# Attention aggregation of a graph kernel: the head sum as three pairwise adds, masks in blocks of five tiles, another load and store order, and projections padded to 125 rows

## The edit

The one reduction over eight rows becomes three adds of halves: 4 rows to 4, 2 to 2, and 1 to 1. Each add of a tile is issued one tile later than the one before it, so the mask matmuls and the copies out run four tiles behind the projections instead of two. Masks are built for five tiles at once instead of two. The two projection matmuls contract over 125 rows instead of 96; rows 96 to 124 of both operands are set to zero once. The store of a chunk's results is queued one chunk later.

```diff
-        xT = pair("xT", [D, COLS])
+        xT = pair("xT", [P, COLS])
...
-                if not first(c):
-                    store(c - 1, 1 - b)
+                if not first(c, 1):
+                    store(c - 2, b)
...
-            def add_heads(c, b, j):
+            for b in range(2):
+                nc.vector.memset(xT[b][D:P, :], 0.0).then_inc(blank, 1)
+
+            def halve(c, b, j):
                 q = place(b, j)
                 wait(dve, src_prod, c * ET + (j + 1))
                 wait(dve, dst_prod, c * ET + (j + 1))
+                nc.vector.tensor_tensor(prod[q][:, 0:H, :], prod[q][:, 0:H, :], prod[q][:, H:2 * H, :],
+                                        ALU.add).then_inc(halved, 1)
+
+            def quarter(c, b, j):
+                q = place(b, j)
+                wait(dve, halved, c * ET + (j + 1))
+                nc.vector.tensor_tensor(prod[q][:, 0:2, :], prod[q][:, 0:2, :], prod[q][:, 2:H, :],
+                                        ALU.add).then_inc(quartered, 1)
+
+            def last_pair(c, b, j):
+                q = place(b, j)
+                wait(dve, quartered, c * ET + (j + 1))
                 wait(dve, sums_done, c * ET + (j - 3))
-                nc.vector.tensor_reduce(part[q][:, :], prod[q][:, :, :].rearrange("p k f -> p f k"),
-                                        AX.X, ALU.add).then_inc(part_ready, 1)
+                nc.vector.tensor_tensor(part[q][:, :], prod[q][:, 0, :], prod[q][:, 1, :],
+                                        ALU.add).then_inc(part_ready, 1)
...
                     wait(dve, part_ready, c * ET + (j - 3))
                     nc.vector.tensor_tensor(prod[q][:, 0:H, :], src_v[s][0:P, 0:V].rearrange("p (h f) -> p h f", h=H),
                                             bc(alpha[b][:, 0:H, j].unsqueeze(2), [P, H, D]), ALU.mult).then_inc(src_prod, 1)
-                    if j or not first(c):
-                        add_heads(*earlier(c, b, j, 1))
+                    if j >= 1 or not first(c):
+                        halve(*earlier(c, b, j, 1))
+                    if j >= 2 or not first(c):
+                        quarter(*earlier(c, b, j, 2))
+                    if j >= 3 or not first(c):
+                        last_pair(*earlier(c, b, j, 3))
                     if j == 0:
                         wait(dve, row_loaded[b], i * 16 + 16)
                         wait(dve, sums_done, (c - 1) * ET)
-                    if j % 2 == 0:
+                    if j % MASKS == 0:
                         masks(c, b, j)
...
-                    if j >= 2 or not first(c):
-                        run_sums(*earlier(c, b, j, 2))
+                    if j >= LAG or not first(c):
+                        run_sums(*earlier(c, b, j, LAG))
...
-        K.w = [sb(f"w_heads{l}", (D, HD)) for l in range(LAYERS)]
+        K.w = [sb(f"w_heads{l}", (P, HD)) for l in range(LAYERS)]
```

More of the change, by code:

```diff
@@ L180, in _ @@
             for l in range(LAYERS):
-                load(K.w[l][:, :], A["L0_gnn_W"][l, :, :])
+                load(K.w[l][0:D, :], A["L0_gnn_W"][l, :, :])
                 for s, name in enumerate(("L0_gnn_att_src", "L0_gnn_att_dst")):
@@ L218, in _ @@
             nc.vector.memset(K.prev_last[:, :], -1.0).then_inc(made, 1)
-            dve.wait_ge(made, 2)
+            for l in range(LAYERS):
+                nc.vector.memset(K.w[l][D:P, :], 0.0).then_inc(made, 1)
+            dve.wait_ge(made, 2 + LAYERS)
             dve.wait_ge(ids_in, n_loads[ids_in])
@@ L252, in _ @@
                 for k, s in ((0, 0), (1, 1), (2, 0)):
-                    go.step(nc.vector.tensor_tensor(prod[:, :], K.w[l][:, :], att[l][s][:, :], ALU.mult))
+                    go.step(nc.vector.tensor_tensor(prod[:, :], K.w[l][0:D, :], att[l][s][:, :], ALU.mult))
                     go.step(nc.vector.tensor_reduce(K.w_att[l][:, k * H:(k + 1) * H],
                                                     prod[:, :].rearrange("p (h d) -> p h d", h=H), AX.X, ALU.add))
-                go.step(nc.vector.tensor_scalar(K.w[l][:, :], K.w[l][:, :], 1.0 / H, None, ALU.mult))
-                go.step(nc.vector.tensor_reduce(K.w_bar[l][:, :], K.w[l][:, :].rearrange("p (h d) -> p d h", h=H),
+                go.step(nc.vector.tensor_scalar(K.w[l][0:D, :], K.w[l][0:D, :], 1.0 / H, None, ALU.mult))
+                go.step(nc.vector.tensor_reduce(K.w_bar[l][:, :], K.w[l][0:D, :].rearrange("p (h d) -> p d h", h=H),
                                                 AX.X, ALU.add))
@@ L724, in aggregate @@
     V = H * D
+    LAG, MASKS = 4, ET // 2
     with Stage(nc, f"aggr{l}") as st:
         sb, pair, bank, sem, sems = st.sb, st.pair, st.bank, st.sem, st.sems
-        xT = pair("xT", [D, COLS])
+        xT = pair("xT", [P, COLS])
         dst_row = pair("dst_row", [P, ET, P], i32)
@@ L744, in aggregate @@
         pool_go, index_ready, blank, sp_go = (sem(n) for n in ("pool_go", "index_ready", "blank", "sp_go"))
+        halved, quartered = sem("halved"), sem("quartered")
         block = st.enter_context(nc.Block())
@@ L756, in body @@
                 sp.sem_inc(sp_go, 1)
-                sp.dma_start(xT[b][:, :], K.pairT[l][c]).then_inc(loaded[b], 16)
-                wait(sp, masks_ready, (c - 1) * (ET // 2))
+                sp.dma_start(xT[b][0:D, :], K.pairT[l][c]).then_inc(loaded[b], 16)
+                wait(sp, masks_ready, (c - 1) * (ET // MASKS))
                 sp.sem_inc(sp_go, 1)
@@ L761, in body @@
                              bc(K.dst_rows[c].unsqueeze(0), [P, EDGES_C])).then_inc(row_loaded[b], 16)
-                if not first(c):
-                    store(c - 1, 1 - b)
+                if not first(c, 1):
+                    store(c - 2, b)
             over_chunks(sp, body)
+            store(CHUNKS - 2, 0)
             store(CHUNKS - 1, 1)
@@ L804, in add_heads @@
                 wait(dve, dst_prod, c * ET + (j + 1))
+                nc.vector.tensor_tensor(prod[q][:, 0:H, :], prod[q][:, 0:H, :], prod[q][:, H:2 * H, :],
[8 more added lines that the diff above has]
+                wait(dve, quartered, c * ET + (j + 1))
                 wait(dve, sums_done, c * ET + (j - 3))
-                nc.vector.tensor_reduce(part[q][:, :], prod[q][:, :, :].rearrange("p k f -> p f k"),
-                                        AX.X, ALU.add).then_inc(part_ready, 1)
+                nc.vector.tensor_tensor(part[q][:, :], prod[q][:, 0, :], prod[q][:, 1, :],
+                                        ALU.add).then_inc(part_ready, 1)
             def masks(c, b, j):
[L811 to L815, removed]
+                rows, at = dst_row[b][:, j:j + MASKS, :], bass.ds(c * ET + j, MASKS)
+                nc.vector.tensor_tensor(same[b][:, j:j + MASKS, :], rows,
+                                        bc(K.dst_f[:, at].unsqueeze(2), [P, MASKS, P]), ALU.is_equal)
+                nc.vector.tensor_tensor(carry[b][:, j:j + MASKS, :], rows,
+                                        bc(K.prev_last[:, at].unsqueeze(2), [P, MASKS, P]), ALU.is_equal).then_inc(masks_ready, 1)
             def body(c, b, i):
@@ L832, in body @@
                         wait(dve, sums_done, (c - 1) * ET)
-                    if j % 2 == 0:
+                    if j % MASKS == 0:
                         masks(c, b, j)
-            dve.wait_ge(blank, 1)
+            dve.wait_ge(blank, 3)
             over_chunks(dve, body)
-            add_heads(CHUNKS - 1, 1, ET - 1)
+            halve(CHUNKS - 1, 1, ET - 1)
+            for j in (ET - 2, ET - 1):
+                quarter(CHUNKS - 1, 1, j)
+            for j in (ET - 3, ET - 2, ET - 1):
+                last_pair(CHUNKS - 1, 1, j)
         @block.scalar
@@ L853, in body @@
                     wait(act, dst_done, c * ET + (j + 1))
-                    wait(act, part_ready, c * ET + (j - 3))
+                    wait(act, halved, c * ET + (j - 3))
                     for h in range(H):
@@ L858, in body @@
                     last.then_inc(dst_prod, 1)
-                    if j >= 2 or not first(c):
-                        out(*earlier(c, b, j, 2), i)
-            act.wait_ge(blank, 1)
+                    if j >= LAG or not first(c):
+                        out(*earlier(c, b, j, LAG), i)
+            act.wait_ge(blank, 3)
             over_chunks(act, body)
-            for j in (ET - 2, ET - 1):
+            for j in range(ET - LAG, ET):
                 out(CHUNKS - 1, 1, j, None)
@@ L870, in run_sums @@
                 s, q = j % 2, place(b, j)
-                if j % 2 == 0:
-                    wait(pe, masks_ready, c * (ET // 2) + (j // 2 + 1))
+                if j % MASKS == 0:
+                    wait(pe, masks_ready, c * (ET // MASKS) + (j // MASKS + 1))
                 wait(pe, part_ready, c * ET + (j + 1))
@@ L890, in body @@
                                      start=True, stop=True).then_inc(dst_done, 1)
-                    if j >= 2 or not first(c):
-                        run_sums(*earlier(c, b, j, 2))
-            pe.wait_ge(blank, 1)
```

(5 more changed lines are left out.)

## The program it belongs to

```python
h = (x @ W).reshape(N, H, D)                     # H = 4 heads, D = 96
...
alpha = p / (denom[dst] + 1e-16)
msg = h[src] * alpha[:, :, None]
out = jax.ops.segment_sum(msg, dst, num_segments=N)
return out.mean(axis=1) + b
```

## Baseline

| what | before |
|---|---|
| median of three runs | 3469.97 us |
| the profiled execution | 3467.2 us |
| its span in the trace | 3465.4 us |
| TensorE matmul busy | 2314.8 us (67%) |
| VectorE busy | 2321.4 us (67%) |
| GpSimd busy | 2037.9 us (59%) |
| ScalarE busy | 1400.1 us (40%) |

### Profiler output for the unedited kernel

How to read it: one execution, slowest core, us unless ns; L and a number is a source line. 1 busy time by engine, 2 the same in 40 slices (tenths; PEclk the granted TensorE clock), 3 DMA queues, 4 the chain that set the end, 5 groups by cost and what they waited for, 6 DMA issues and landing times. The chain is left out here.

```text
span 3465.4 us, 48155 instructions
## 1 busy us (share of the span) xinstructions
PE 2314.8 (67%) x12174; PEld 1725.8 (50%) x12174; DVE 2321.4 (67%) x5135; ACT 1400.1 (40%) x3837; POOL 2037.9 (59%) x1589
## 2 busy tenths in 40 slices
PE   0557655646888864877774588886544543899885
PEld 0456555533545443877764354544422222676763
DVE  3555665567999975221224799997667675888882
ACT  0223222213555530443432355553055563665662
POOL 2777777703666632756550266664188882488887
PEclk9766666657999988676765799998966665888896
DMA  2566766612444458999993243334878786778761
GB/s 59 145 179 182 197 186 177 187 55 70 113 113 113 113 126 207 256 287 272 282 272 123 68 114 111 109 109 113 212 179 199 190 202 156 192 183 191 177 153 34
DMA packets 197822, 555.00 MB, mean 160 GB/s; under 512 B 109455, under 2 KB 116848, under 8 KB 178546
## 3 DMA queue, kind: packets, MB, share of 16 engines
q1 hardware_dynamic: 105998, 490.25, 52.1%
q0 software_dynamic: 89600, 62.77, 9.2%
q10 hardware_dynamic: 2148, 1.08, 0.1%
HBM read 347.28 MB, written 211.20 MB: 161 GB/s over the span
## 5 line engine op out<-in xcount | busy, mean ns | idle before, releaser
L784 POOL DMA_INDIRECT out_rows<-aggr_out_row,aggr_index x400 | 534.4, 1336 | 375.2 <-issue 248.6
L806 DVE TENSOR_REDUCE aggr_part<-aggr_prod 125x96 f32<-125x768 f32 x400 | 584.4, 1461 | 0.1
L856 ACT ACTIVATE aggr_prod<-aggr_dst_v,aggr_alpha_c 125x96 f32<-125x96 f32 x1600 | 413.3, 341 | 398.9 <-PE aggr_dst_v L889 346.6
L454 POOL DMA_INDIRECT first_pairs<-in_x,first_index x400 | 484.3, 1211 | 134.9 <-issue 116.7
L886 PE MATMUL aggr_src_v<-all_w_heads,aggr_xT 96*125 96x384 f32 x800 | 340.1, 507 | 16.7 <-DMA aggr_xT<-pairT 16.7
L1181 POOL DMA_INDIRECT nodes_src_row<-out_rows,nodes_index x200 | 305.1, 1525 | 73.7 <-issue 55.9
L1371 POOL DMA_INDIRECT out<-edges_final,edges_index x200 | 299.1, 1496 | 77.6 <-issue 70.3
L1052 POOL DMA_INDIRECT second_row_edge<-out_rows,second_index x200 | 288.9, 1445 | 73.7 <-issue 55.9
L889 PE MATMUL aggr_dst_v<-all_w_heads,aggr_xT 96*125 96x384 f32 x800 | 327.2, 491 | 0.0
L875 PEld LDWEIGHTS aggr_sums<-aggr_part,aggr_same 125*125 125x125 f32 x800 | 118.1, 187 | 336.5 <-issue 210.5
L1192 PE MATMUL nodes_dense<-nodes_resT,all_w_bar 96*96 96x500 f32 x200 | 140.2, 873 | 201.4 <-DMA nodes_resT<-x1T 201.4
(11 more groups left out here) (227 smaller groups left out, 5413.1 us busy)
## 6 DMA issues: line engine op xcount, KB each, us to landing
aggr_xT<-pairT SPq DMA_DIRECT2D x40, 937.5 KB
norm_row<-out_rows SPq DMA_DIRECT2D x40, 840.0 KB
aggr_dst_row<-in_dst SPq DMA_DIRECT2D x40, 610.4 KB
h0T<-first_normT_node SPq DMA_DIRECT2D x20, 937.5 KB, 8.8
pairT<-first_normT_edge SPq DMA_DIRECT2D x20, 937.5 KB, 13.4
second_resT_node<-h0T SPq DMA_DIRECT2D x20, 937.5 KB
second_resT_edge<-pairT SPq DMA_DIRECT2D x20, 937.5 KB
x1T<-second_resT_node SPq DMA_DIRECT2D x20, 937.5 KB
```

The source lines that it names most:

```text
L454: pool.indirect_dma_start(pairs[b][:, j, :], None, A["x"], bass.IndirectOffsetOnAxis(index[b][:, j:j + 1], 0)).then_inc(gathered[b], 16)
L784: pool.indirect_dma_start(K.out[l][:, :], bass.IndirectOffsetOnAxis(index[b][:, j:j + 1], 0), out_row[b][:, j, :], None, bounds_check=N - ...
L806: nc.vector.tensor_reduce(part[q][:, :], prod[q][:, :, :].rearrange("p k f -> p f k"), AX.X, ALU.add).then_inc(part_ready, 1)
L856: last = nc.scalar.activation(prod[q][:, H + h, :], dst_v[s][0:P, h * D:(h + 1) * D], ACT.Copy, scale=alpha[b][:, H + h, j:j + 1])
```

## On the chip

Faster: a run takes 4.1% less time than it did.

The kernel takes 3329.12 us (3324.62 to 3338.25, four runs) against 3471.59 us for the kernel before in the same comparison: a ratio of 0.9589, 95% interval 0.9562 to 0.9616, or 142.5 us less. The profiled execution took 3338.25 us, with a span of 3336.4 us.

The account below looks back on a forecast made before the run. VectorE bounds the aggregation: 0.46 + 0.88 + 0.29 + 0.2, about 1.85 us a tile, plus 0.15 for lumps and chunk starts, about 2.0 instead of 2.19 over 400 tiles, 75 to 85 us less: 3388 us, between 3330 and 3480.

Parts of the forecast that it names:

- the costs of the instructions: On VectorE in the aggregation, the adds of 384, 192 and 96 elements take some 0.46, 0.26 and 0.16 us, 0.88 together.
- The wait of the multiplication for the add right before it: On VectorE, each multiplication waits for the add issued right before it, put at 0.2 us more a tile.
- VectorE's sum: VectorE's work for an aggregation tile: 0.46 multiplication, 0.88 adds, 0.29 masks and 0.2 wait, about 1.85 us.
- the lumps and chunk starts: In the aggregation, building masks for five tiles at once and starting chunks cost some 0.15 us a tile.
- the 2.19 us set against the new pace: VectorE's time for an aggregation tile before the change: 1.40 reduction, 0.33 masks and 0.46 multiplication, 2.19 us.
- TensorE's need of 1.85 us: TensorE, with no wait between, needs 1.85 us for an aggregation tile's four matmuls, level with VectorE after the change.
- The 136 us: The most the change could save over 400 aggregation tiles, if they ran at TensorE's 1.85 us: 136 us.
- the rows and the clock: Zero rows in the projection matmuls cost TensorE nothing, since the columns stay, and its clock is already full.
- the rival on GpSimd: Indirect DMAs held for all 1.17 us of adds and masks need about 2.4 us a tile: near 3555 us; slower: 0.16.
- it seems held only at an early point: Sign against slower: an indirect DMA on GpSimd whose last 0.30 us met an elementwise add still took 1.21 us.

## Looking back

### Why the prediction had the cause right and the gain too small

**The main cause.** The adds are cheaper than the reduction, and VectorE set the pace of both aggregation stages: before, it was busy for 277.62 of 280 us in the first and 317.13 of 320 in the second. With the whole change kept but the one reduction put back, the kernel took 3459.8 us, 0.998 of the time before; with the adds it takes 3329.12 us, 0.9589. The reduction took 1.40 us of VectorE a tile, the three adds 1.09, the wait behind the last of them included. A tile's share of the masks fell from 0.33 to 0.29 us, 16 us over 400 tiles at the most; with the reduction put back, 6 us were measured, an interval of 0.996 to 1.0. Over 400 tiles the pace fell from 2.22 to 1.843 us, which is the 148 us less that the two stages take up to their last projection; the longer tail of the sums gives back 5 us.

**Right: the costs of the instructions.** The adds were put at 0.46, 0.26 and 0.16 us, by the time per element of a multiplication and a mask. They measured 0.46, 0.27 and 0.17 us where nothing waits. The wait of the multiplication for the add right before it was put at 0.2 us, with no measurement behind it; it came to 0.36 less 0.17, so the figure was lucky. Moving the last add ahead of the other two, so that the wait vanishes, made the kernel 44 us faster. VectorE's sum was predicted at 1.83 us a tile, rounded to 1.85. From start to start it measured 1.81: 0.47 for the multiplication, 0.46, 0.27 and 0.36 for the adds, 0.29 for the masks, less 0.19 in every fifth tile, where a mask follows the last add. That 1.85 is also nearly the measured pace is chance, as the pace of 1.843 holds more than this sum.

**Wrong: the lumps and chunk starts, put at 0.15 us a tile, and with them the forecast.** On VectorE's 1.85 us the prediction set 0.15 us for the tiles in which the masks of five tiles are built at once (the lumps) and for the starts of chunks of ten tiles. That made 2.0 us, 75 to 85 us less, and 3388 us. The time came out at 3329 us, just under the lower bound of 3330. No measurement stood behind the 0.15 us. The pace of 1.843 less the 1.81 of VectorE's own work leaves about 0.04 us for both; VectorE's idle time before the multiplication that is put down to TensorE, 6.8 us in 280, is 0.045 us a tile. With masks of two tiles instead of five that wait is gone and the kernel takes 3316.35 us, 1.815 us a tile: lumps of five cost 0.03 us more than lumps of two. So about 0.11 of the 0.15 us were not there, 44 us over 400 tiles. The rest of the miss is smaller: VectorE's 1.85 us were 1.81 (16 us), and the 2.19 us set against the new pace were a sum without chunk starts, where before ran at 2.22 (10 us); the longer tail takes 5 us back.

**Wrong: TensorE's need of 1.85 us.** It made TensorE look level with VectorE, with nothing in hand to make up for a lump. The 1.85 us was the distance of two source projections in the trace of before, taken as free of waits. It wasn't: the weight load of the mask matmul between them carried a wait for VectorE's reduction. These are rows of the timeline of before:

```profile
1000.63 0.81 PE L889 MATMUL aggr_dst_v<-all_w_heads,aggr_xT 96*125 96x384 f32 x2
...
1001.29 0.29 PEld L875 LDWEIGHTS aggr_sums<-aggr_part,aggr_same 125*125 125x125 f32 x2 [0.48 <-DVE aggr_part L806]
1001.30 0.46 PE L875 MATMUL aggr_sums<-aggr_part,aggr_same 125*125 125x96 f32 x2
...
1001.59 0.38 PE L878 MATMUL aggr_sums<-aggr_out_row,aggr_carry 125*125 125x96 f32 x2
```

With that load late, the first mask matmul took 0.29 us to the next start. In the changed kernel, where the load is done ahead, it takes 0.19:

```profile
1001.04 0.51 PEld L902 LDWEIGHTS aggr_sums<-aggr_part,aggr_same 125*125 125x125 f32 x2
...
1001.36 0.35 PE L902 MATMUL aggr_sums<-aggr_part,aggr_same 125*125 125x96 f32 x2
...
1001.55 0.38 PE L905 MATMUL aggr_sums<-aggr_out_row,aggr_carry 125*125 125x96 f32 x2
```

With the last add moved ahead, TensorE was busy for 280.00 of 280 us and made 162.25 tiles, 1.726 us each. Beside VectorE's 1.81 us TensorE therefore has some 0.08 us a tile in hand, 0.4 us in five tiles. In the changed kernel TensorE waited for VectorE's last add 30 times in 280 us, 9.9 us in all, once for each block of masks. At 1.843 us a tile against 1.726 it lost 0.6 us in five tiles by them, of which 0.4 was in hand; the other 0.2 us is the 0.04 us a tile that lumps and chunk starts cost. That this is why they cost so little is worked out from these rows; no run changed TensorE's pace alone. The 136 us that the prediction gave as the most at TensorE's 1.85 us were passed too, but mainly because before ran at 2.22 and not 2.19 us a tile: at 1.843 us, TensorE's lower need accounts for only 3 us of it.

**Right: the rows and the clock.** Zero rows were to cost nothing. With the projections over 96 rows again the kernel took 3332.83 us, with matmuls of the same mean, 499 and 486 ns, and a granted clock of 1.00 (the 2.4 GHz level) in both. The Trainium skill's page "TensorE: Matmul & The Clock Gate", in its section "Why this matters for your kernels", has a single matmul over 32 rows take as long as one over 128; the trace agrees for 96 against 125, at the 499 and 486 ns above.

**Right: the rival on GpSimd did not come.** Slower was to come about if GpSimd's indirect DMA were held for all the 1.17 us of adds and masks of a tile; against that the prediction set that it seems held only at an early point. Its mean fell instead, from 1336 to 1265 ns, although VectorE's elementwise work on two SBUF operands rose from 0.33 to some 1.17 us a tile. Rows of the timeline after show both cases:

```profile
995.58 0.80 DVE L833 TENSOR_TENSOR aggr_carry<-aggr_dst_row,all_prev_last 125x625 f32<-125x625 int32 x1
995.65 1.80 POOL L789 DMA_INDIRECT out_rows<-aggr_out_row,aggr_index  x1 [1.10 <-ACT aggr_out_row L874]
...
997.76 1.19 POOL L789 DMA_INDIRECT out_rows<-aggr_out_row,aggr_index  x1 [0.31 <-issue]
...
998.33 0.55 DVE L812 TENSOR_TENSOR aggr_prod<-aggr_prod 125x384 f32<-125x384 f32 x1
```

The DMA that starts while a mask runs takes 1.80 us; the one that an add meets 0.57 us after its start takes 1.19. Between 860 and 1140 us 49 of 151 indirect DMAs start with neither an add nor a mask running. Each meets one later, and all take 1.19 to 1.20 us. GpSimd then starts one every 1.5 us and keeps up with 1.843.

### What to carry to other kernels

A reduction over a short strided axis is worth checking against pairwise adds: 768 elements in took 1.40 us, and 384 + 192 + 96 elements out took 0.9. The order of such adds matters as well: here an instruction that waits for the one right before it on VectorE costs some 0.2 us more, and two others put between them take that back. And the floor of an engine that does not set the pace can't be read from the distance of its instructions, even where they look contiguous: here a wait on the weight load inside the stretch (0.12 us of 1.85) hid its slack, and it is slack that can make up for lumps of work on the other engine. Last, a sum for the kernel after should hold the same terms as the one for before: chunk starts stood in one and not in the other here.

### What the runs showed of the hardware that was not expected

- Order alone moved 44 us: with the last add of a tile followed by an instruction that does not wait for it, the next start is 0.17 us behind its own; with the multiplication that does, 0.28 to 0.36 us where TensorE isn't waited for. The Trainium skill's page "VectorE: DVE Perf Modes", in its section "The DRAIN you can't avoid", reports that eight copies with a semaphore after each took as long as with one after the last, so that the semaphore costs nothing extra there. The measurement of this chain of adds differs, and it decides.
- GpSimd's indirect DMA was held only where an add or a mask of VectorE was already running at its start: 1.80 us with 0.73 us of a mask left, 1.19 us where an add began 0.57 us later, and that add's 0.55 us is not longer either. The Trainium skill's page "SBUF — State Buffer", in its section "Who interferes with whom", has VectorE instructions with two SBUF inputs contend with GpSimd instructions that read SBUF, and reductions not. The trace agrees with that: in the kernel before, an indirect DMA that started with 0.37 us of a reduction left took 1.19 us.
- TensorE ran for 280 us without a pause on 1.726 us a tile, at a granted clock of 1.00 (the 2.4 GHz level). The clock was 1.00 in before as well, with 243 us busy of 280.
